# Middle batches written out in place of a loop, and more PSUM banks for the heads of the last batch

### Which function is being tuned?

```python
q = jnp.einsum('btc,hdc->bhtd', x, Wq)
k = jnp.einsum('btc,hdc->bhtd', x, Wk)
gate_v = jnp.einsum('btc,hec->bthe', x, Ws)
w, sel = jax.lax.top_k(gate_v, K)
mix_v = jnp.einsum('bthk,bthke->bthe', jax.nn.sigmoid(w), one_hot(sel, E))
proj_v = jnp.einsum('btc,edc->bted', x, Wv)
v = jnp.einsum('bthe,bted->bhtd', mix_v, proj_v)
probs = jax.nn.softmax(jnp.einsum('bhid,bhjd->bhij', q * scale, k), axis=-1)
attn = jnp.einsum('bhij,bhjd->bihd', probs, v)
mask_o = one_hot(top_k(einsum('btc,hec->bthe', x, Wd), K)).sum(axis=3)
res = jnp.einsum('bthe,bthd,efd->bthf', mask_o, attn, Wo).sum(axis=2)
```

### What does the change do?

The loop over the batches 1 to 6 becomes a Python loop, so that its six passes are written out one behind the other, with constants in place of the loop's register. In the last batch the heads take their score banks in turn from four (S0, S1, F0, F1) and the banks for the transposed probabilities from two (TB, F2). The buffers `nmax` and `pr` have four slots in place of two, in all batches. In the last batch the first steps also wait for the keys and for the copies out of the values' banks.

```diff
+NPR = 4
-        nmax = sb("nmax", [P, 2])
-        pr = sb("pr", [P, 2, T])
+        nmax = sb("nmax", [P, 4])
+        pr = sb("pr", [P, 4, T])
+        def score_banks(b):
+            return (S0, S1, F0, F1) if is_last(b) else (S0, S1)
+        def probs_banks(b):
+            return (TB, F2) if is_last(b) else (TB,)
...
-            second = eng.alloc_register("second")
-            with eng.Fori(1, NB - 1) as b:
-                schedule(stages, [(of(("heads",), b, -1), fronts(b))])
-
-                eng.reg_mov(second, b)
-                c = eng.snap(second, min_val=1, max_val=NB - 2)
-                schedule(stages, [(of(("experts",), c, 1), after_heads(c, -1))])
+            for b in range(1, NB - 1):
+                schedule(stages, [(of(("heads",), b, -1), fronts(b)), (of(("experts",), b, 1), after_heads(b, -1))])
...
                     wait(pe, oa_r, b, 0)
+                    wait(pe, keys_r, b, NP)
+                    wait(pe, pv_r, b, NT)
...
             def free(b, turn):
-                if turn > 2:
-                    before = TURN.index(turn - 2)
+                ahead = len(score_banks(b))
+                if turn > ahead:
+                    before = TURN.index(turn - ahead)
...
-                            pe.matmul((S0, S1)[(turn + odd) % 2][:, :], qs[half, j % 3, r, :], keys[half, p, :], start=True, stop=True).then_inc(s_ps[0], 1)
+                            pe.matmul(S[(turn + odd) % len(S)][:, :], qs[half, j % 3, r, :], keys[half, p, :], start=True, stop=True).then_inc(s_ps[0], 1)
...
-                        if m >= 1 or is_last(b):
-                            wait(pe, pT_r, b, m)
-                        transposes(TB, lambda j: pr[:, m % 2, j * P:(j + 1) * P]).then_inc(p_T[0], 1)
+                        if m >= len(TP) or is_last(b):
+                            wait(pe, pT_r, b, m - len(TP) + 1)
+                        transposes(TP[m % len(TP)], lambda j: pr[:, m % NPR, j * P:(j + 1) * P]).then_inc(p_T[0], 1)
...
-                        if x >= 2:
-                            wait(s, p_T, b, x - 1)
+                        if x >= NPR:
+                            wait(s, p_T, b, x - NPR + 1)
...
-                        if m >= 2:
-                            wait(v, s_out, b, COPIED[STEP_AT["head", m - 2]])
+                        if m >= NPR:
+                            wait(v, s_out, b, COPIED[STEP_AT["head", m - NPR]])
```

More of the change, by code:

```diff
@@ L995, in steps @@
                 hd = hdT if is_last(b) else hdB
+                S, TP = score_banks(b), probs_banks(b)
                 for k in range(first, end):
                     kind, x, turn = step_of(k)
-                    bank_k = (S0, S1)[turn % 2]
+                    bank_k = S[turn % len(S)]
                     if kind == "head":
@@ L1217, in steps @@
                         wait(s, p_T, b, m + 1)
-                        s.activation(prT[:, m % 3, :], TB[:, :], ACT.Copy).then_inc(pT_r[0], 1)
+                        s.activation(prT[:, m % 3, :], TP[m % len(TP)][:, :], ACT.Copy).then_inc(pT_r[0], 1)
                     kind, x, turn = step_of(k)
-                    bank_k = (S0, S1)[turn % 2]
+                    bank_k = S[turn % len(S)]
                     if kind == "queries":
@@ L1230, in steps @@
                             wait(s, rden_r, b, max(0, 2 * (i - 1)))
-                        s.activation(pr[:, x % 2, :], bank_k[:, :], ACT.Exp, bias=nmax[:, x % 2:x % 2 + 1], accum_out=den[:, i % 2, h:h + 1]).then_inc(s_out[0], 1)
+                        s.activation(pr[:, x % NPR, :], bank_k[:, :], ACT.Exp, bias=nmax[:, x % NPR:x % NPR + 1], accum_out=den[:, i % 2, h:h + 1]).then_inc(s_out[0], 1)
                     if kind == "mixed":
@@ L1542, in steps @@
             def steps(b, first, end):
+                S = score_banks(b)
                 for k in range(first, end):
@@ L1546, in steps @@
                         wait(v, s_ps, b, TURN[k - 1])
-                        v.tensor_tensor(xout[:, m, :], (S0, S1)[TURN[k - 1] % 2][:, 0:P], (x5 if is_last(b) else xout)[:, m, :], ALU.add).then_inc(xout_r[0], 1)
+                        v.tensor_tensor(xout[:, m, :], S[TURN[k - 1] % len(S)][:, 0:P], (x5 if is_last(b) else xout)[:, m, :], ALU.add).then_inc(xout_r[0], 1)
                     kind, m, turn = step_of(k - 1)
@@ L1554, in steps @@
                         wait(v, s_ps, b, turn)
-                        v.tensor_tensor(on[:, half, :], (S0, S1)[turn % 2][:, :].rearrange("p (h d) -> p h d", d=DS), rden[:, m % 2, :].unsqueeze(2).to_broadcast([P, HS // 2, DS]), ALU.mult).then_inc(on_r[0], 1)
+                        v.tensor_tensor(on[:, half, :], S[turn % len(S)][:, :].rearrange("p (h d) -> p h d", d=DS), rden[:, m % 2, :].unsqueeze(2).to_broadcast([P, HS // 2, DS]), ALU.mult).then_inc(on_r[0], 1)
                     kind, m, turn = step_of(k)
@@ L1558, in steps @@
                         wait(v, s_ps, b, turn)
-                        if m >= 2:
-                            wait(v, s_out, b, COPIED[STEP_AT["head", m - 2]])
-                        v.tensor_reduce(nmax[:, m % 2:m % 2 + 1], (S0, S1)[turn % 2][:, :], X_AXIS, ALU.max, negate=True).then_inc(nmax_r[0], 1)
+                        if m >= NPR:
+                            wait(v, s_out, b, COPIED[STEP_AT["head", m - NPR]])
+                        v.tensor_reduce(nmax[:, m % NPR:m % NPR + 1], S[turn % len(S)][:, :], X_AXIS, ALU.max, negate=True).then_inc(nmax_r[0], 1)
                     if k in BUILD_AT:
```

### Where does the old version spend its time?

One profiled execution on the slowest core, in us unless ns is written; L12 is line 12 of the kernel. 1 busy time (PEld: TensorE's weight loads), 2 busy tenths in 40 slices (PEclk: granted clock), 3 DMA queues, 4 the chain that ended last, 5 costly groups with the idle time before them and its releaser, 6 DMA issues. The chain is left out here.

```text
span 2992.5 us, 45343 instructions
## 1 busy us (share of the span) xinstructions
PE 2503.9 (84%) x15660; PEld 1542.3 (52%) x15660; DVE 1556.1 (52%) x2640; ACT 1361.7 (46%) x2923; POOL 802.5 (27%) x376
## 2 busy tenths in 40 slices
PE   4886899889897898889898898978988898976676
PEld 2354347544565546654465445754456544753454
DVE  4224673547536483455735475364834557347432
ACT  0232236462455525563364624645255633643354
POOL 1001650018301290014600174011910147015200
PEclk6886899999899998999899998999989999998798
DMA  2110110103010120112101030101201121000111
GB/s 76 42 50 1 33 39 8 51 15 89 2 43 15 43 62 2 43 29 57 34 1 57 15 79 12 43 15 43 61 2 43 29 57 33 15 19 15 23 29 33
DMA packets 210740, 101.70 MB, mean 34 GB/s; under 512 B 137367, under 2 KB 189620, under 8 KB 210492
## 3 DMA queue, kind: packets, MB, share of 16 engines
q1 hardware_dynamic: 205052, 95.74, 11.4%
q10 hardware_dynamic: 5440, 2.75, 0.3%
HBM read 77.48 MB, written 20.99 MB: 33 GB/s over the span
## 5 line engine op out<-in xcount | busy, mean ns | idle before, releaser
L721 POOL TENSOR_TENSOR prod<-pv,mixv 128x1024 f32<-128x1024 f32 x190 | 610.5, 3257 | 251.9 <-ACT pv L1179 172.7
L1561 DVE TENSOR_REDUCE nmax<-bank 128x1 f32<-128x512 f32 x512 | 341.1, 687 | 595.2 <-PE bank L1015 592.8
L1218 ACT ACTIVATE prT<-bank 128x512 f32<-128x512 f32 x512 | 305.7, 597 | 624.5 <-PE bank L736 620.9
L1015 PE MATMUL bank<-keys,qs 64*128 64x512 f32 x896 | 279.6, 702 | 191.6 <-ACT pr L1231 61.5
L660 POOL TENSOR_TENSOR rstd<-vareps,minus_half 128x4 f32<-128x4 f32 x48 | 48.5, 1010 | 1288.7 <-DVE vareps L1325 1288.7
L1231 ACT ACTIVATE pr<-bank,nmax 128x512 f32<-128x512 f32 x512 | 349.9, 686 | 82.4 <-DVE nmax L1561 81.0
L736 PE MATMUL bank<-ident,pr 128*128 128x128 f32 x2048 | 353.5, 299 | 35.5 <-ACT prT L1218 35.5
L736 PEld LDWEIGHTS bank<-ident,pr 128*128 128x128 f32 x2048 | 243.2, 151 | 269.2 <-issue 216.6
L1119 ACT ACTIVATE arena<-bank 128x512 f32<-128x512 f32 x256 | 152.9, 597 | 473.0 <-PE bank L848 423.0
L1052 PE MATMUL bank<-prT,vals 128*64 128x128 f32 x3584 | 264.5, 293 | 47.5 <-ACT prT L1218 47.5
L1523 DVE TENSOR_REDUCE vals<-prod 128x128 f32<-128x1024 f32 x224 | 269.3, 1209 | 42.5 <-POOL prod L721 42.5
(11 more groups left out here) (231 smaller groups left out, 3274.2 us busy)
## 6 DMA issues: line engine op xcount, KB each, us to landing
Wg<-in_L_ffn_Wg SPq DMA_DIRECT2D x64, 256.0 KB, 2.7
Wu<-in_L_ffn_Wu SPq DMA_DIRECT2D x64, 256.0 KB, 3.1
Wd<-in_L_ffn_Wd SPq DMA_DIRECT2D x64, 256.0 KB, 3.8
out_rows<-on SPq DMA_DIRECT2D x32, 512.0 KB, 2.6
onR<-out_rows SPq DMA_DIRECT2D x32, 512.0 KB, 3.8
xin<-in_L_attn_x SPq DMA_DIRECT2D x8, 256.0 KB, 4.0
mask_rows<-masko SPq DMA_DIRECT2D x8, 256.0 KB, 4.3
maskR<-mask_rows SPq DMA_DIRECT2D x8, 256.0 KB, 6.6
```

The source lines that it names most:

```text
L721: g.tensor_tensor(*value_piece(n), ALU.mult).then_inc(vprod_r[0], 1)
L1015: pe.matmul((S0, S1)[(turn + odd) % 2][:, :], qs[half, j % 3, r, :], keys[half, p, :], start=True, stop=True).then_inc(s_ps[0], 1)
L1218: s.activation(prT[:, m % 3, :], TB[:, :], ACT.Copy).then_inc(pT_r[0], 1)
L1561: v.tensor_reduce(nmax[:, m % 2:m % 2 + 1], (S0, S1)[turn % 2][:, :], X_AXIS, ALU.max, negate=True).then_inc(nmax_r[0], 1)
```

### How fast was the old version?

| what | before |
|---|---|
| median of 3 runs | 2995.16 us (2993.34 to 3004.03) |
| the profiled execution: time | 2994.33 us |
| its span | 2992.5 us, 45343 instructions |
| PE busy | 2503.9 us (84%) |
| DVE / ACT / POOL busy | 1556.1 us (52%) / 1361.7 us (46%) / 802.5 us (27%) |
| mean granted TensorE clock | 0.929 |
| instruction queues q8 and q14 | 2.36 MB and 0.85 MB |

### Did it help?

Faster: a run takes 1.6% less time than it did.

The changed kernel takes 2947.89 us (median of 4 runs, 2940.53 to 2954.08) against 2994.25 us in the same comparison (4 runs, 2988.66 to 3004.03): ratio 0.9843, 95% interval 0.9821 to 0.9864, so 41 to 54 us are gone and the median difference is 46.4 us. The profiled execution took 2954.08 us and its span is 2952.4 us, 40.1 us under that of before; it is one of the two slower ones of the four runs.

What follows compares the result with a forecast made beforehand. The prediction took TensorE, busy 84% of the span, to bound both places, so its idle and slow-clock time could return: 2995 - 26 (loop) - 18 (last batch) = 2951 us, between 2930 and 2973 us.

Steps and rivals of the forecast that it cites:

- the loop: Six middle batches, five jumps back: writing them out returns 5.3 us a jump after other waits, 26 us in all.
- the last batch: Last batch's heads: four score banks and two transpose banks remove 20 us of TensorE waits over about 160 us; 18 us counted.
- The gap: Behind each jump back TensorE stands idle before the first scores; written out, about 3.0 us a jump should return.
- the clock behind the jump: In the 25 us behind each jump the granted clock is 0.73, against 0.93 at loop exit; about 4.5 us a jump.
- The number of executed instructions hardly changes: Loop written out: the claim that the executed instruction count stays nearly the same; no size in us given.
- the scores' waits for their banks: Last batch, 140 us of heads: scores wait 9.1 us for the exponential, 3.1 us for the queries' copy; four banks remove both.
- the transposes' wait for theirs: Last batch, 140 us of heads: transposes wait 5.4 us for the one transposed-probability bank; two banks remove it.
- new waits and a denser ScalarE: Last batch: value matmuls' 11.8 us wait may grow and ScalarE, 75 of 140 us, gets denser; 18 us counted, not 20.
- The way to the other side: Six written-out batches: longer straight code starves sequencers and lowers the clock, 10 us a batch, near 3012 us; slower 0.03.

### Why the predicted time was right and its terms were not

The forecast was 2951 us (2930 to 2973) and faster; measured were 2947.89 us. The time held because two sizes missed in opposite directions, and that is luck: the loop gave 17.3 us where 26 was counted, the last batch 34.7 us where 18 was, each measured alone; together they gave 46.4 us where 44 was counted.

**The main cause.** About two thirds of the gain come from the last batch, and most of that from its four score banks. With the last batch's changes alone and the loop kept the kernel was 34.7 us faster (ratio 0.9883, 0.9847 to 0.9920), with the loop written out alone 17.3 us (0.9941, 0.9916 to 0.9965). From the store of batch 6 to that of batch 7 the time fell from 192.4 to 158.0 us. With four score banks and still one bank for transposed probabilities it is 165.6 us; with two banks for transposed probabilities and still two score banks it is 193.0 us.

**The loop, 26 us forecast, 17.3 us measured; mis-sized.** The forecast counted 3.0 us of gap and 4.5 us of clock behind each of five jumps and kept 5.3 us of the 7.5. (The 4.5 us are 25 x 0.18, while the two clocks that it names, 0.73 and 0.93, are 0.20 apart; nothing hangs on it.) The gap went as said: the idle 2.73 to 3.10 us behind a jump are gone, and the first scores take 1.13 us in place of 2.08. The term that failed is the clock behind the jump, which did rise but did not come back as time. Means over the five passes that begin behind a jump, or at its place (a pass starts at its first `nrm_o` step, with which the causal attention begins; the last column is the changed kernel with 1.99 us of idle time put into TensorE at these places):

| mean of five passes | before | after | idle time put in |
|---|---|---|---|
| experts' first matmul to the start of the next pass, us | 113.0 | 109.0 | 111.4 |
| start of the pass to the next experts' first matmul, us | 237.5 | 237.4 | 240.9 |
| TensorE busy in that second stretch, us | 201.4 | 199.3 | 203.6 |
| TensorE idle in it, us | 36.0 | 38.2 | 37.3 |
| granted clock in it | 0.94 | 0.96 | 0.93 |

So in these traces a jump cost 4.0 us at its own place and, on average, nothing behind it: in the kernel after TensorE is busy 2.1 us less and idle 2.1 us more. How the lead is lost is seen in one pass of each kernel. The first scaled output of the heads (`on`) stands 56.7 us behind the start of the pass with the loop (2235.64 - 2178.98) and 53.6 us without it (2222.99 - 2169.38). That lead of 3.1 us is 2.9 us at the third such output, 1.2 us at the fourth (149.5 and 148.4 us) and nothing at the next experts, 235.9 and 235.8 us into the pass:

```profile
2414.89 1.13 PE L848 MATMUL bank<-h1T,Wg 128*128 128x512 f32 x2
```

```profile
2405.15 1.30 PE L852 MATMUL bank<-h1T,Wg 128*128 128x512 f32 x2
```

(The passes began at 2178.98 us, kernel before, and at 2169.38 us, kernel after.) Beside it stand a lower clock in the 25 us from 125 us on, at the gates, 0.86 where the pass that was behind had 0.93, and more idle time over the whole stretch, 38.3 against 36.1 us. That the one brings the other is not shown. It isn't a rule either: with the idle time put in and no loop, the lower clock did cost 3.4 us up to the next experts.

**"The number of executed instructions hardly changes": wrong.** It fell by 3815, and by 3783 with the loop alone written out, as every semaphore value in the loop had come from a register. No part of the measured time is shown to hang on it: from a pass's start to the next experts the two kernels take 237.5 and 237.4 us.

**The last batch, 18 us forecast, 34.7 us measured; mis-sized, mechanism right.** The forecast named the scores' waits for their banks (9.1 and 3.1 us in 140 us) and the transposes' wait for theirs (5.4 us) and said both would go; both went. Three things were too small:

- It left out the two small releasers of the same bank, the mixed outputs' copy and the scaled output: 5.3 us of waits over the whole stretch (2.8 + 2.5). They went too. Over the whole stretch 26.2 us of waits disappeared, not 20.
- It took 2 us off for new waits and a denser ScalarE. There were next to none (1.0 us): the value products' wait is 13.2 us before and after.
- It gave nothing for the clock. The idle times of before had TensorE at half clock now and then in the last batch itself, as in this line of the kernel before, where a pair of scores takes 2.08 us:

```profile
2889.27 2.08 PE L1015 MATMUL bank<-picks,qs 64*128 64x512 f32 x4 [1.45 <-ACT pr L1231]
```

The clock of the stretch rose from 0.96 to 1.00 and PE's busy time for the same matmuls fell by 9.1 us. The page "TensorE: Matmul & The Clock Gate" of the Trainium skill (section "A second HAM failure mode: psum-queue depth-cycling") tells of a bf16 kernel in which brief idle times between groups of matmuls, as it goes round its PSUM banks, keep switching the array between half and full clock; this float32 trace agrees, with a clock of 0.96 before, when the idle times stood between the groups, and 1.00 after.

**Which bank matters, and why not both alike.** TensorE works in program order: two scores, transposes of the head two back, the value product, transposes, the next two scores. With two score banks the next scores need the second exponential, which ScalarE runs only behind the copy of the last transposes. One such chain in the kernel before (the lines between these are left out):

```profile
2844.11 0.63 PE L736 MATMUL bank<-ident,pr 128*128 128x128 f32 x4 [0.78 <-ACT prT L1218]
2844.78 0.60 ACT L1218 ACTIVATE prT<-bank 128x512 f32<-128x512 f32 x1
2845.27 0.68 ACT L1231 ACTIVATE pr<-bank,nmax 128x512 f32<-128x512 f32 x1
2846.19 1.13 PE L1015 MATMUL bank<-picks,qs 64*128 64x512 f32 x4 [1.45 <-ACT pr L1231]
```

With two score banks and a second bank for transposes the transposes no longer waited, and TensorE waited for the exponentials instead: 39.5 us of waits in place of 40.4 us. With four score banks and one bank for transposes 21.1 us of score waits went and 6.1 us of transposes' waits stayed, and only then did the second bank take those: 8.3 us between the stores (166.3 to 158.0 us), of which 6.1 us are the wait.

**The way to the other side did not occur.** Straight code starved nothing: the sum of the six passes is 2083.3 us against 2094.1 us, and the instruction queues (q8 and q14) moved less than before, 2.10 + 0.56 MB against 2.36 + 0.85 MB.

### What carries over to other kernels?

A wait list names the next wait, not the price of removing one: the transposes' 6.1 us of waits were worth nothing until the scores' banks were free, and then 8.3 us. Where an in-order engine goes round two buffers and waits for the release of the last, count all releasers of that buffer together, and add the clock that the idle times cost the matmuls beside them. A slow clock at one place of a long pass can't be added up as a gain: here it came to nothing behind the loop's jumps and to 3.4 us behind idle time that was put in. Follow the lead to the next mark that both kernels share before it is counted.

### What did the runs show of the hardware?

A jump back of the loop left TensorE idle for 2.73 to 3.27 us (ten jumps in the two kernels with a loop) where the written-out program had no gap. The page "Advanced Engine Details and Errata" of the Trainium skill (section "Control Flow Timing") gives about 51 ns for an unconditional branch and 108 ns for a compare-and-branch; the measured gap at this loop's end is over 20 times either, so a branch of that length is at most a small part of it. What fills the rest of the gap (fetching the body's start again, or something else) no run here took apart.

The mean granted clock of the 25 us from a pass's first `nrm_o` step was 0.72 to 0.74 behind all ten jumps. In the five written-out kernels without idle time put in it was 0.93 or more at 20 of the 25 places and 0.80 at five. An idle time of 1.99 us put into TensorE, with the ordinary waits around it, made it 0.70 to 0.84 at its five places.

The same work takes different times from run to run, mostly by the clock. The stretch from the last batch's front to the store of batch 6 has the same matmuls in all eight profiled kernels and took 269.3 to 277.8 us: TensorE was busy 209.7 to 218.2 us of it, at a clock of 0.89 to 0.86, and idle 58.7 to 62.5 us. A middle pass without a jump took 341.3 to 353.3 us. The four runs of the changed kernel fall into 2940.5 and 2942.4 us at a mean clock of 0.938, and 2953.4 and 2954.1 us at 0.933 and 0.932. A difference of one or two passes in a single pair of traces is therefore no evidence.
